# Sixteen-token steps with whole inverses in the delta-rule attention of a conditioned block

**Trace summary.** One profiled execution on the slowest core, in us unless ns is written; L12 is line 12 of the kernel. 1 busy time (PEld: TensorE's weight loads), 2 busy tenths in 40 slices (PEclk: granted clock), 3 DMA queues, 4 the chain that ended last, 5 costly groups with the idle time before them and its releaser, 6 DMA issues.

```text
span 285.0 us, 8346 instructions; the slowest of 8 cores (279.3 to 285.0 us)
## 1 busy us (share of the span) xinstructions
PE 220.1 (77%) x3384; PEld 183.5 (64%) x3384; DVE 211.4 (74%) x519; ACT 149.7 (53%) x361; POOL 125.2 (44%) x267
## 2 busy tenths in 40 slices
PE   0596759739869699498595997999897819996882
PEld 0585548527648587357494985798596708986782
DVE  0025449995996999939699999696899997984423
ACT  0345693564954776737393387279741514424240
POOL 0000007444278778462779812467388700325100
PEclk9996886977978979869799999569999975999998
DMA  5997000000000000000000000000000000000000
GB/s 123 330 311 250 2 2 0 2 0 2 3 2 2 3 3 0 0 2 5 2 3 0 3 2 22 0 2 22 5 2 0 21 0 22 3 2 21 18 21 18
DMA packets 3926, 8.81 MB, mean 31 GB/s; under 512 B 688, under 2 KB 2352, under 8 KB 3504
## 3 DMA queue, kind: packets, MB, share of 16 engines
q1 hardware_dynamic: 3888, 8.28, 9.4%
HBM read 7.23 MB, written 1.05 MB: 29 GB/s over the span
## 4 chain that ended last, share of the span: by engine, by line
DVE 33%; PE 30%; POOL 13%; ACT 11%; issue 9%; DMA 2%; SPq 1%; DVEq 0%; ACTq 0%; POOLq 0%
DVE prod L577 10%; DVE acc L469 8%; DVE u_lane L583 6%; PE banks L1184 5%; PE banks L952 3%; POOL lower L291 3%; ACT k_heads L793 3%; PE banks L1173 3%; POOL low_tmp L289 2%; ACT q_heads L804 2%; DMA BsT<-w_bs 2%; PE banks L1154 2%; PE banks L1109 2%; DVE lower L529 2%; PE banks L926 2%
## 5 line engine op out<-in xcount | busy, mean ns | idle before, releaser
L469 DVE SCALAR_TENSOR_TENSOR acc<-pre,col,acc 128x256 f32<-128x256 f32 (+1 forms) x90 | 48.0, 599 | 12.9 <-ACT acc L736 12.9
L577 DVE TENSOR_TENSOR prod<-lower,u_lane 128x64 f32<-128x64 f32 (+7 forms) x128 | 53.8, 460 | 0.7
L583 DVE TENSOR_REDUCE u_lane<-prod 128x16 f32<-128x64 f32 (+7 forms) x128 | 42.7, 373 | 0.0
L1173 PE MATMUL banks<-region,WfcT 128*128 128x128 f32 x256 | 32.5, 289 | 1.7 <-ACT region L870 1.7
L1173 PEld LDWEIGHTS banks<-region,WfcT 128*128 128x128 f32 x256 | 31.7, 205 | 2.3 <-issue 2.3
L952 PE MATMUL banks<-yT,WqkvT 128*128 128x256 f32 (+1 forms) x120 | 29.6, 405 | 1.8 <-ACT yT L707 0.8
L1184 PE MATMUL banks<-region,WprojT 128*128 128x128 f32 x256 | 31.0, 281 | 0.0
L1184 PEld LDWEIGHTS banks<-region,WprojT 128*128 128x128 f32 x256 | 30.0, 196 | 1.2 <-issue 1.2
L952 PEld LDWEIGHTS banks<-yT,WqkvT 128*128 128x128 f32 x120 | 23.5, 237 | 6.9 <-issue 2.9
L804 ACT ACTIVATE q_heads<-qT,cst 128x256 f32<-128x256 f32 x64 | 26.3, 500 | 0.0
L793 ACT ACTIVATE k_heads<-kbT,cst 128x256 f32<-128x256 f32 x60 | 24.7, 496 | 0.7 <-DVE kbT L508 0.6
(11 more groups left out here) (117 smaller groups left out, 444.3 us busy)
## 6 DMA issues: line engine op xcount, KB each, us to landing
region<-w_map SPq DMA_DIRECT2D x1, 2048.0 KB, 10.6
WfcT<-w_fc SPq DMA_DIRECT2D x1, 1024.0 KB, 15.1
WprojT<-w_proj SPq DMA_DIRECT2D x1, 1024.0 KB, 17.0
out<-region SPq DMA_DIRECT2D x8, 128.0 KB, 1.7
WqkvT<-w_qkv SPq DMA_DIRECT2D x3, 256.0 KB, 6.2
xT<-x SPq DMA_DIRECT2D x3, 256.0 KB, 7.3
xT<-x SPq DMA_DIRECT2D x2, 128.0 KB, 5.5
WbaseT<-w_base SPq DMA_DIRECT2D x1, 256.0 KB, 4.4
```

Source lines behind the costliest of these rows:

```text
L469: done[a] = tick(dve.scalar_tensor_tensor(out=part, in0=pre[:, c % 2, s, a * B:(a + 1) * B, k:k + n], scalar=taps[:, s, a, k:k + 1], in1=p ...
L577: made[h] = tick(dve.tensor_tensor(prod[:, h, :, :, 0:n], row.broadcast_to([P, MH // 2, BLK, n]), u[:, half[h], start:end].rearrange("p m ...
L583: done[h] = tick(dve.tensor_reduce(u[:, half[h], end - BLK:end], prod[:, h, :, :, 0:n], AX_X, ALU.add))
L1173: last = pe.matmul(dst[:, f * P:(f + 1) * P], WfcT[:, k, at:at + P], zT[:, k * P:(k + 1) * P], start=(k == 0), stop=(k == CB - 1))
```

**Timings so far.**

- time, median of 3 runs: 289.65 us (286.28 to 291.74)
- span of the profiled execution, slowest core: 285.0 us
- VectorE busy: 211.4 us (74%)
- ScalarE, GpSimd busy: 149.7 us, 125.2 us
- convolution, L469 on VectorE: 48.0 us, 90 instructions
- substitution, L577 and L583 on VectorE: 53.8 and 42.7 us, 128 instructions each
- head copies, L793 and L804 on ScalarE: 24.7 and 26.3 us
- elimination, L291 and L289 on GpSimd: 22.3 and 19.4 us
- FFN, L1173 and L1184 on TensorE: 32.5 and 31.0 us

**Reference program.**

```python
# conditioned linear layer: a base weight and eight rank-16 terms, weighed by cond_8 (w)
out = jnp.einsum('btc,oc->bto', x, W_base) + b_base
h = jnp.einsum('btc,erc->bter', x, As)
out = out + jnp.einsum('bter,eor,be->bto', h, Bs, w) * (ALPHA / R)
# attention on it
q, k, v = (silu(short_conv(y @ W.T, conv)) for each)      # causal, 4 taps
beta = sigmoid(y @ Wb.T)
q, k = l2norm(q), l2norm(k)                               # per head
def step(S, inp):                                         # per head, over 256 tokens, q scaled by 1/4
    q_t, k_t, v_t, b_t = inp
    v_new = (v_t - jnp.einsum('bhd,bhdm->bhm', k_t, S)) * b_t[..., None]
    S = S + jnp.einsum('bhd,bhm->bhdm', k_t, v_new)
    o_t = jnp.einsum('bhd,bhdm->bhm', q_t, S)
    return (S, o_t)
o = o * rsqrt(mean(o * o) + EPS) * o_norm_w               # per head
x = x + o @ Wo.T
# second conditioned layer, one 256 x 256 weight for each sequence, then a spiking FFN
z = x @ (sum_g cond[g] * weight[g] * mask).T + bias
y = square(relu(z @ W_fc.T)) @ W_proj.T                   # 1024 hidden
x = x + spikes_in_5_steps(y) / 5
```

**Change tried.** The recurrence now runs in 16 steps of 16 tokens, and the front in four chunks of 64 tokens. For each chunk, VectorE builds the inverse of each head's 16 x 16 triangle as a whole, by 14 column steps (28 dependent operations, and five around them), for two heads of a sequence in each partition; it is turned once, and in each step TensorE multiplies the residual by it. Blocks, crossing products and substitution are gone. Two heads share a 32-row operand, and are kept apart by parity columns; the keys stay unnormalised, and their squared lengths, read from the diagonal of their own products, enter through a factor at the triangle and a length at the values. The low-rank term is folded into one base weight for each sequence ahead of the tokens. Projections carry three tokens more, and the convolution reads them from their bank of PSUM. The passing banks are five instead of two, each piece with a bank of its own choice, and every engine has an order of its own. The root on GpSimd is one power operation. The FFN's buffers are doubled.

```diff
-CHUNK_TOKENS = (32, 64, 64, 64, 32)
-WIN, BLK = 32, 4
...
+CHUNK, STEP, WIN = 64, 16, 32
...
+        def invert(eng, then, c):
+            eng.wait_ge(gamma_ready, c + 1)
+            eng.wait_ge(const_loaded, 16)
+            if c:
+                eng.wait_ge(inv_tok_ready, c)
+            rows = lower_rows()
+            full = [P, 2, STEP, STEP]
+            gram_rows = grams[:, 0:2 * STEP * STEP].rearrange("p (t u s) -> p u t s", u=2, s=STEP)
+            then(eng.tensor_tensor(rows, gram_rows, gamma[:, :, :].rearrange("p u (t s) -> p u t s", s=1).broadcast_to(full),
+                                   ALU.mult))
+            flat = lower[:, :, 0:STEP * STEP]
+            then(eng.tensor_tensor(flat, flat, const["neg_strict"].rearrange("p (u x) -> p u x", u=1).broadcast_to(
+                [P, 2, STEP * STEP]), ALU.mult))
+            for j in range(1, STEP - 1):
+                shape = [P, 2, STEP - 1 - j, j]
+                tmp = low_tmp[:, :, 0:shape[2], 0:j]
+                then(eng.tensor_tensor(tmp, rows[:, :, j + 1:STEP, j:j + 1].broadcast_to(shape),
+                                       rows[:, :, j:j + 1, 0:j].broadcast_to(shape), ALU.mult))
+                then(eng.tensor_tensor(rows[:, :, j + 1:STEP, 0:j], rows[:, :, j + 1:STEP, 0:j], tmp, ALU.add))
+            diagonal = lower[:, :, :].rearrange("p u (t y) -> p u t y", y=STEP + 1)[:, :, :, 0:1]
+            then(eng.memset(diagonal.rearrange("p u t y -> p u (t y)"), 1.0))
+            if c == 0:
+                eng.wait_ge(zero_ready, 1)
+            for u in range(2):
+                last = eng.tensor_tensor(
+                    inverse[:, :, u, u * STEP:(u + 1) * STEP], rows[:, u, :, :],
+                    gamma[:, u, :].rearrange("p (t s) -> p t s", t=1).broadcast_to([P, STEP, STEP]), ALU.mult)
+                if u == 0:
+                    then(last)
+            last.then_inc(inverse_ready, 1)
...
+            def pair_queries(c):
+                pool.wait_ge(qact_ready, c + 1)
+                if c:
+                    wait_full(pool, ("score", c - 1))
+                else:
+                    pool.wait_ge(const_loaded, 16)
+                for q in range(Q):
+                    last = pool.tensor_scalar(q_pair[:, :, q, :], q_act[:, :, :], quad[:, q:q + 1], 1.0, ALU.mult, ALU.mult)
+                last.then_inc(qpair_ready, 1)
...
             def root(w):
+                pool.wait_ge(var_ready, w + 1)
+                if w >= 2:
+                    pool.wait_ge(otok_ready, w - 1)
+                pool.tensor_tensor(o_root[:, w % 2, :], o_var[:, w % 2, :], const["neg_half"].broadcast_to([P, 2 * PAIRS]),
+                                   ALU.pow).then_inc(root_ready, 1)
...
+            def add_base(j):
+                a, pair = j // 2, j % 2
+                wait_full(dve, ("weff", j))
+                dve.wait_ge(base_loaded, 16)
+                freed(("weff", j), dve.tensor_tensor(
+                    Weff[:, a, 2 * pair:2 * pair + 2, :], ring_bank(("weff", j)).rearrange("p (b o) -> p b o", b=2),
+                    WbaseT[:, a, :].rearrange("p (u o) -> p u o", u=1).broadcast_to([P, 2, C]), ALU.add))
...
+            def convolve(s, a, c):
+                name = (s + str(a), c)
+                n = "kvq".index(s)
+                dve.wait_ge(init_ready[s, a], c + 1)
+                src = ring_bank(name)[:, 0:B * LAP].rearrange("p (b t) -> p b t", b=B)
+                part = acc[:, n, a, :].rearrange("p (b t) -> p b t", b=B)
                 for k in range(TAPS - 2, -1, -1):
+                    ins = dve.scalar_tensor_tensor(out=part, in0=src[:, :, k:k + CHUNK], scalar=taps[:, n, a, k:k + 1],
+                                                   in1=part, op0=ALU.mult, op1=ALU.add)
+                    if k:
+                        after(tick(ins))
+                freed(name, ins)
...
+            def gammas(c):
+                evicted(dve, ("gram", c))
+                dve.wait_ge(beta_ready, c + 1)
+                if c:
+                    dve.wait_ge(length_ready, c)
+                    dve.wait_ge(inverse_ready, c)
+                diagonal = grams[:, :].rearrange("p (t y) -> p t y", y=DIAGONAL)[:, :, 0:2 * STEP].rearrange(
+                    "p t (u s) -> p u t s", s=STEP)[:, :, :, 0:1].rearrange("p u t s -> p u (t s)")
+                dve.tensor_scalar(key_ss[:, :, :], diagonal, L2_EPS * L2_EPS, None, ALU.max).then_inc(ss_ready, 1)
+                dve.wait_ge(ss_ready, c + 1)
+                after(tick(dve.reciprocal(key_inv[:, :, :], key_ss[:, :, :])))
+                dve.tensor_tensor(gamma[:, :, :], key_inv[:, :, :], beta[:, :, :], ALU.mult).then_inc(gamma_ready, 1)
...
+            def turn_inverses(c):
+                dve.wait_ge(inverse_ready, c + 1)
+                if c >= 2:
+                    dve.wait_ge(u_full, SC * (c - 1))
+                dve.transpose(inv_tok[:, c % 2, :, :, :].rearrange("p l u t -> p t u l"), inverse[:, :, :, :]
+                              ).then_inc(inv_tok_ready, 1)
...
+            def residual(s):
+                c = s // SC
+                dve.wait_ge(ks_full, s)
+                evicted(dve, ("v_tok", c))
+                if s >= 3:
+                    dve.wait_ge(u_full, s - 1)
+                here = slice((s % SC) * PAIRS, (s % SC + 1) * PAIRS)
+                dve.tensor_tensor(resid[:, s % 2, :], v_tok[:, c % 2, here, :].rearrange("p l m -> p (l m)"),
+                                  banks[:, CHAIN, 0:PAIRS * D], ALU.subtract).then_inc(resid_ready, 1)
...
+            def widen(s):
+                dve.wait_ge(u_full, s + 1)
+                if s >= 2:
+                    dve.wait_ge(answer_full, s - 1)
+                    dve.wait_ge(state_full, s - 1)
+                shape = [P, B, PAIRS * D]
+                dve.tensor_tensor(u_wide[:, s % 2, :, :],
+                                  banks[:, CHAIN, P:2 * P].rearrange("p (u x) -> p u x", u=1).broadcast_to(shape),
+                                  quad.rearrange("p (b x) -> p b x", x=1).broadcast_to(shape), ALU.mult).then_inc(u_ready, 1)
...
+            def keep_state(s):
+                dve.wait_ge(state_full, s + 1)
+                if s >= 2:
+                    dve.wait_ge(from_state, s - 1)
+                shape = [P, CB * B, Q, D]
+                dve.tensor_tensor(state[:, (s + 1) % 2, :, :].rearrange("p g (q m) -> p g q m", q=Q),
+                                  banks[:, STATE, 0:CB * B * D].rearrange("p (g u m) -> p g u m", u=1, m=D).broadcast_to(shape),
+                                  quad.rearrange("p (g q m) -> p g q m", g=1, m=1).broadcast_to(shape), ALU.mult
+                                  ).then_inc(state_ready, 1)
...
+            def parity_keys(c):
+                src = convolved("k", c)
+                if c >= 2:
+                    act.wait_ge(ks_full, SC * (c - 1) - 1)
+                    wait_full(act, ("score", c - 2))
+                    wait_full(act, ("k_tok", c - 2))
+                if c == 0:
+                    act.wait_ge(const_loaded, 16)
+                for u in range(2):
+                    last = act.activation(k_par[:, c % 2, :, u, :], src, ACT.Silu, scale=par_col[:, u:u + 1])
+                last.then_inc(kpar_ready, 1)
...
+            def pair_keys(c):
+                src = convolved("k", c)
+                if c:
+                    wait_full(act, ("gram", c - 1))
+                else:
+                    act.wait_ge(head_ready, 2)
+                for q in range(Q):
+                    last = act.activation(k_pair[rows_of(q), :, q, :], src[rows_of(q), :, :], ACT.Silu)
+                last.then_inc(kpair_ready, 1)
...
+            def lora(j):
+                a, pair = j // 2, j % 2
+                pe.wait_ge(bsw_ready, 1)
+                dst = take(("weff", j))
+                filled(("weff", j), pe.matmul(dst, AsR[:, a * P:(a + 1) * P], Bsw[:, 2 * pair:2 * pair + 2, :], start=True, stop=True))
...
+            def base(h, a):
+                name = ("y%d" % a, h)
+                pe.wait_ge(x_loaded[h], 16)
+                dst = take(name)
+                if h == 0 and a == 0:
+                    for j in range(2 * CB):
+                        evicted(pe, ("weff", j))
+                for b in range(B):
+                    for k in range(CB):
+                        last = pe.matmul(dst[:, b * P:(b + 1) * P], Weff[:, k, b, a * P:(a + 1) * P], xT[:, h, k, b, :],
+                                         start=(k == 0), stop=(k == CB - 1), skip_group_check=True)
+                filled(name, last)
...
+            def project(s, a, c):
+                name = (s + str(a), c)
+                tokens_ready(c)
+                if c == 0:
                     pe.wait_ge(weight_loaded[s], 16)
+                dst = take(name)
+                for k in range(CB):
+                    last = pe.matmul(dst[:, 0:B * LAP], WqkvT[:, "kvq".index(s), k, a * P:(a + 1) * P],
```

(154 more changed lines are left out.)

1134 lines of the change are left out of this document (412 added, 722 removed).

**After the run.** Run time went down by 12.4%.

The kernel after takes 252.76 us (median of 4 runs, 251.64 to 257.11) where the kernel before takes 289.82 in the runs beside it: a ratio of 0.876, 95% interval 0.865 to 0.887, so 37 us are gone. The profiled execution has a span of 252.0 us, against 285.0 before.

The account below looks back on a forecast made before the run. The prediction took TensorE to bound the kernel: 210 to 220 us of work, about 10 us of loading ahead and perhaps 30 us of idling give a span of 245 and a time of 248 us, range 226 to 272.

Parts of the forecast that it names:

- The direction and the time: Whole kernel: 248 us, 226 to 272; chance 0.84 of faster by over 2%, 0.08 within 2%, 0.08 slower.
- no engine bound the old kernel by itself: Middle of the kernel before: the chain of waits gives VectorE 33%, TensorE 30%, GpSimd and ScalarE another 24%.
- VectorE's work: VectorE over the whole kernel: about 160 us from 211, losing the substitution and gaining inversions, widening and keeping.
- The inversions: VectorE's triangle solve: four inversions of 33 dependent operations at 0.29 us, 9 us each, 36 in all.
- widening: VectorE in the state steps: widening and keeping cost 0.69 us for 512 columns, 30 times, so 21 us.
- A state step alone: One of the 16 state steps by itself: about 5 us.
- TensorE's work: TensorE over the whole kernel: hardly shrinks from 220.1 us, estimated at 210 to 220 us.
- So TensorE bounds, and idles perhaps 30 us.: Whole kernel after: TensorE is the bound and idles perhaps 30 us instead of 65.
- the 16 steps at 80 us: State steps: 16 take 80 us, less than TensorE's own work in that time.
- about 10 us of loading ahead: Start of the kernel: about 10 us of loading ahead of TensorE's work.
- The rival that was named: State steps: TensorE's fixed order makes each take 14 us, 294 us in all; chance of slower by over 2% 0.08.
- the 70 assumed: The rival's time outside the 16 steps: 45 us ahead of them and 25 behind.

**Why the prediction was right, and where it was wrong.**

The change made the kernel faster by 37 us, and the largest cause that the runs show is the solve of the triangles, which held the windows' chain in the old kernel. On VectorE, products and sums of 96.5 us in 256 instructions gave way to 31.0 us of column steps in 112, and these stand ahead of the state instead of inside its chain. With the substitution alone left out of the old kernel, and nothing of the new one in it, the time fell from 287.75 to 256.4 us, by 31 us. The new column steps cost 16 us of this back: without them the new kernel took 237.0 us instead of 252.8. The other half of the old solve is GpSimd's elimination: with it alone left out of seven of the eight windows, the old kernel took 270.3 us, 17 less. The two were not left out together, so they can't be added. Nor is the solve shown to be all: with the substitution out of the old kernel and the column steps out of the new one, the new one is still 19 us faster (237.0 against 256.4), and how this splits among the elimination, TensorE's smaller work, ScalarE's copies, the banks and the orders stays open.

**The direction and the time.** 248 us were predicted (226 to 272), 252.8 measured. That no engine bound the old kernel by itself, and that much of what was gained would come from VectorE's and GpSimd's part in the solve, was right.

**VectorE's work.** Predicted at 160 us, measured 157.2. The inversions were taken as 36 us in all and were 43 (31.0 in the column steps, 12.0 in the operations around them), widening (spreading the solved values over a sequence's columns) and keeping (copying the state out) as 21 and were 21.3. The total fits in part by luck: 33 operations at 0.29 us are 9.6 us each, 38 in all; the terms that were named, 211.4 less 96.5 plus 36 plus 21, give 172 and not 160; and the convolution, which fell from 48.0 to 34.1 us, was not among them. A state step alone was taken as 5 us; where nothing stands between, widening follows widening after 4.8 us (205.2 to 210.0).

**TensorE's work.** Predicted at 210 to 220 us, measured 197.5. The work hardly shrank, as said; the clock rose from 0.883 to 0.931, because TensorE waits less. At full clock the busy times are 194 us before and 184 after (busy time times mean clock, an estimate, since the mean also covers idle time). That leaves 10 of the 23 us to less work. The step that missed is the clock: the prediction priced TensorE at the rate of the old kernel's rows, at which these 184 us would be 208, just under its range. In the old kernel without the substitution, the same 3,384 instructions gave 194 us too, at clocks up to 0.968.

**"So TensorE bounds, and idles perhaps 30 us."** This step failed. TensorE idles 54.5 us. With the 28 column operations of each inversion left out of the new kernel, and no TensorE work with them, the time fell from 252.8 to 237.0 us: VectorE's work still sets the pace ahead of the first state step and in the steps: 7.5 of the 16 us were the first step coming earlier, 8.3 the steps, none behind the last one. TensorE bounds only the last 72 us, where it is busy for 63.9. The prediction had the 16 steps at 80 us, hidden behind TensorE's work; from the first widening to the last they took 160 us. The worst place is the first inversion. All that the prediction counted as "about 10 us of loading ahead" is at the start; it didn't count that no state step can begin before the first inverse, while TensorE's fixed order has run out of work. TensorE waits 9.9 us for it, of its 54.5. Stretches of the kernel after (TensorE, its loads, VectorE, ScalarE, GpSimd, clock):

```profile
38.00:44.00 6.00, 3.31 (x132) 2.61 (x132) 3.37 (x6) 5.82 (x11) 6.00 (x5) 1.00 0.02 4
44.00:50.00 6.00, 0.00 (x0) 0.00 (x0) 5.32 (x21) 0.00 (x0) 0.16 (x1) 0.70 0.00 0
50.00:57.00 7.00, 3.38 (x145) 3.17 (x147) 6.56 (x17) 1.26 (x2) 0.00 (x0) 0.50 0.01 2
57.00:63.00 6.00, 5.31 (x164) 4.96 (x160) 5.04 (x13) 1.39 (x3) 0.00 (x0) 0.75 0.03 7
```

Between 44 and 50 us VectorE works almost alone, and the clock of TensorE falls; between 50 and 57, when TensorE has work again, it has it at 0.50, the lower of its two levels. The Trainium skill, TensorE: Matmul & The Clock Gate, section "What's actually happening", says that the slow level is the resting state and that activity lifts it; by that rule, the trace agrees.

The two misses ran against each other: 13 to 23 us less of TensorE busy than predicted, 25 more of idle. The time came out 5 us above the forecast; right by its size, not by each step.

**The rival that was named**, sixteen steps of 14 us each behind unrelated work, for 294 us, came about in part: the sixteen widenings lie between 56.3 and 216.7 us, 10.7 us apart on average, twice the 4.8 us that a step takes alone. The mechanism is there, with 5.9 us of waiting in a step where 9 were assumed; ahead of the steps and behind them the kernel took 20 us more than the 70 assumed (56 and 35).

**What stays open.** What the five banks, the new orders, the fold and ScalarE's saved copies are worth by themselves wasn't tried. With three of four inversions on GpSimd the new kernel took 282.0 us, so 29 of the 37 us can be lost by where they run, but part of that loss is the order in which the roots then come. And with some 40 us of unrelated GpSimd work added, the new kernel took 264 to 269 us; how much of it is VectorE held beside GpSimd (its busy time rose by 6 and 9 us), and how much a later root, isn't separated.

**What to carry to other kernels.**

Where the chain changes engine every few microseconds, ask of each piece whether it stands inside the loop that carries the state or ahead of it: 31 us of work ahead of it did better than 96 inside, but the first of it must be covered by other work, or TensorE idles and restarts at half its clock (0.50 granted here). Price TensorE not at the rate of the old rows alone: busy time times granted clock was the same 194 us in two kernels with the same instructions, while the clock moved the busy time by up to 19 us. Work on an engine that seems free is not free: small products on GpSimd stretch VectorE's two-input instructions beside them, and any work there delays whatever GpSimd owes the others.

**What the runs showed of the hardware.**

VectorE was held beside some of GpSimd's work. Its product of 112 columns took 2.37 us instead of 0.28 beside a GpSimd product of two inputs and 2.35 us, one of 52 columns 0.59 to 0.64 instead of 0.21 beside GpSimd's scaled copies of the queries, and one of 88 columns 0.57 instead of 0.25 beside its products of a tile with a number. The convolution of the kernel after, with one input in PSUM and one in SBUF, was never held: its 72 instructions took at most 486 ns (480 in the mean), three of them, from 71.4 us on, beside the queries' copies, while before, with both in SBUF, the longest of 90 took 2,029 ns. The Trainium skill, SBUF — State Buffer, section "🔬 SBUF: two separate sides", says that VectorE and GpSimd share a pair of ports that one of them holds for a whole instruction, among others for VectorE operations with two SBUF inputs against GpSimd operations that read SBUF. With that rule the trace agrees in these cases. It does not beside the power operation, which reads two small inputs from SBUF and takes up to 5.4 us: VectorE's products of two SBUF inputs took their usual 0.21 to 0.27 us there, nine of them wholly within the 5.41 us of one length from 158.0 us on, so the measurement decides. Reading the convolution from PSUM thus did more than save a copy.

The power operation on GpSimd was dear: 2.90 us for 16 columns, eight times, and 5.42 us for 32, four times.

```profile
L383 POOL TENSOR_TENSOR o_root<-o_var,cst 128x16 f32<-128x16 f32 x8 | 23.2, 2899 | 63.7 <-DVE o_var L546 63.7
...
L362 POOL TENSOR_TENSOR length<-key_ss,cst 128x32 f32<-128x32 f32 x4 | 21.7, 5423 | 10.7 <-DVE key_ss L463 10.6
```

For the answer's root it replaced thirteen small operations with their waits, which took 4.6 us, from 258.6 to 263.2 us, in the last window of the kernel before, so there it still saved. The first key length stood in the way of the first inversion, though: VectorE, by its order, waited 2.5 us for it.
